# Four-layer graph network, 32 graphs: weights loaded and prepared layer by layer, and another order of each graph's steps

## What was changed

The loads are issued in another order, each layer's weights count on a semaphore of their own, and the raw weights lie in other buffers (`tprob[3]`, `h[3]`, `xs[3]`, `prob[3]`, vectors in `tprob[1]`, `tprob[2]`, `xs[3]`). The preparation is cut into pieces with times of their own in the plans of four engines: ScalarE casts the high parts, VectorE makes the two attention columns and the low parts of layers 0 and 1, GpSimd the low parts of layer 3 and of the convolutions, and TensorE turns the second matrix among the first graph's steps. All four plans have new times, and the graphs start 61.17 apart in the plans instead of 61.45.

```diff
-PREPARE = [(12.0, 'gat_weights'), (30.0, 'conv_weights')]
+PE_PREPARE = [(38.82, 'w1t', 0)]
+ACT_PREPARE = [(31.42, 'hi0', 0), (47.11, 'hi1', 0), (57.36, 'hi3', 0), (61.86, 'ch', 0), (61.88, 'ch', 1), (61.90, 'ch', 2), (61.92, 'ch', 3)]
+DVE_PREPARE = [(35.99, 'g0', 0), (47.35, 'g1', 0), (59.98, 'g3', 0)]
+POOL_PREPARE = [(61.85, 'lo3', 0), (75.55, 'cl', 0), (75.57, 'cl', 1), (75.59, 'cl', 2), (75.61, 'cl', 3)]
...
 DVE_PLAN = """
-    6.139:mk:0:0 6.149:mk:1:0 17.795:mk:2:0 25.318:st:0:0 26.801:av:0:0 26.872:st:0:1 27.269:av:0:1
-    33.579:nm:0:0 37.334:nm:0:1 48.829:lo:0:0 50.882:lo:0:1 60.216:qq:0:0 60.255:qq:0:1 68.392:qq:0:2
...
+    3.003:mk:0:0 8.232:mk:1:0 16.626:st:0:0 25.040:av:0:0 25.317:st:0:1 26.172:mk:2:0 26.523:av:0:1
+    31.521:nm:0:0 36.069:nm:0:1 44.804:lo:0:0 47.174:lo:0:1 60.004:qq:0:0 63.817:qq:0:1 65.481:qq:0:2
...
+            load_x(0, 0)
+            load_w(w0_raw, gat_w[0], w0_in)
+            load_a(0, w0_in)
             load_adj(0, 0)
-            load_x(0, 0)
-            for i, a in enumerate(gat_a):
-                sp.dma_start(vectors[:, i, :], ...).then_inc(weights_in, DMA)
-            for i, w in enumerate((gat_w[0], gat_w[1], gat_w[2], conv_root[0], ...)):
-                sp.dma_start(raw(i), ...).then_inc(weights_in, DMA)
+            load_x(1, 0)
+            load_w(w1_raw, gat_w[1], w1_in)
+            load_a(1, w1_in)
+            load_adj(1, 0)
+            load_w(w3_raw, gat_w[2], w3_in)
+            load_a(2, w3_in)
+            load_x(2, 0)
+            for i, w in enumerate((conv_root[0], conv_rel[0][1], conv_root[1], conv_rel[1][1])):
+                load_w(wc_raw[i], w, wc_in)
             for c in range(2):
                 sp.dma_start(bias[:, c, :], ...)
-                    .then_inc(weights_in, DMA)
-            load_adj(1, 0)
-            load_x(1, 0)
-            load_x(2, 0)
-            sp.wait_ge(weights_ready, N_SPLITS)
+                    .then_inc(wc_in, DMA)
             load_adj(2, 0)
+            sp.wait_ge(w3_ready, 2)
+            load_x(3, 0)
+            sp.wait_ge(wc_ready, 4)
             load_adj(3, 0)
-            load_x(3, 0)
...
 # ScalarE
+                if what == "hi0":
+                    act.wait_ge(w0_in, 2 * DMA)
+                    act.activation(wg_hi[0][:, :, 0:D], w0_raw, ACT.Copy).then_inc(hi_done, 1)
+                elif what == "hi1":
+                    act.wait_ge(w1_turned, 1)
+                    act.activation(wg_hi[1][:, :, 0:D], w1, ACT.Copy).then_inc(hi_done, 1)
...
 # VectorE
+                if what == "g0":
+                    dve.wait_ge(w0_in, 2 * DMA)
+                    turned_vectors(0, w0_raw, 0).then_inc(w0_ready, 1)
+                    dve.wait_ge(hi_done, 1)
+                    dve.tensor_tensor(wg_lo[0][:, :, 0:D], w0_raw, wg_hi[0][:, :, 0:D].bitcast(F32), ALU.subtract)\
+                        .then_inc(w0_ready, 1)
...
                 elif what == "nm":
-                    if i in (1, 2):
+                    if i == 0:
+                        dve.wait_ge(masks_ready[s], 3 * n + 3)
+                    elif i in (1, 2):
...
 # TensorE
-            pe.wait_ge(weights_in, 12 * DMA)
-            for k in range(K):
-                for o in range(K):
-                    mm = pe.transpose(ps[3][:, k, o * P:(o + 1) * P], raw(W1_RAW)[:, o, k * P:(k + 1) * P], ident[:])
-            mm.then_inc(w1_turned, 1)
+                if what == "w1t":
+                    pe.wait_ge(w1_in, 2 * DMA)
+                    for k in range(K):
+                        for o in range(K):
+                            mm = pe.transpose(ps[3][:, k, o * P:(o + 1) * P], w1_raw[:, o, k * P:(k + 1) * P], ident[:])
+                    mm.then_inc(w1_turned, 1)
...
                 elif what == "vl":
-                    if n == 0 and s == 0 and t == 0:
-                        pe.wait_ge(weights_ready, 2 * g + 2)
+                    if n == 0 and t == 0 and i == 0:
+                        pe.wait_ge(w0_ready, 2)
+                    if n == 0 and t == 0 and (i == 1 or s > 0):
+                        pe.wait_ge(w1_ready, 2)
+                    if n == 0 and t == 0 and (i == 3 or s > 1):
+                        pe.wait_ge(w3_ready, 2)
```

More of the change, by code:

```diff
@@ L19 @@
 GAT_OF_LAYER = {0: 0, 1: 1, 3: 2}
[L20 to L27, removed]
-PREPARE = [(12.0, 'gat_weights'), (30.0, 'conv_weights')]
-PE_PLAN = """
[L30 to L38, removed]
@@ new lines @@
+STARTS = [0.00, 61.17, 122.35, 183.52, 244.70, 305.87, 367.04, 428.22, 489.39, 550.56, 611.74, 672.91,
+          734.09, 795.26, 856.43, 917.61, 978.78, 1039.96, 1101.13, 1162.30, 1223.48, 1284.65, 1345.82,
+          1407.00, 1468.17, 1529.35, 1590.52, 1651.69, 1712.87, 1774.04, 1835.22, 1896.39]
+PE_PREPARE = [(38.82, 'w1t', 0)]
+ACT_PREPARE = [(31.42, 'hi0', 0), (47.11, 'hi1', 0), (57.36, 'hi3', 0), (61.86, 'ch', 0), (61.88, 'ch', 1), (61.90, 'ch', 2), (61.92, 'ch', 3)]
+DVE_PREPARE = [(35.99, 'g0', 0), (47.35, 'g1', 0), (59.98, 'g3', 0)]
@@ new lines @@
+POOL_PREPARE = [(61.85, 'lo3', 0), (75.55, 'cl', 0), (75.57, 'cl', 1), (75.59, 'cl', 2), (75.61, 'cl', 3)]
+PE_PLAN = """
+    36.922:tn:0:0 38.889:tn:0:1 44.804:vl:0:0 50.039:vl:0:1 51.774:vl:0:2 53.416:vl:0:3 55.943:ot:0:0
+    65.552:tr:0:0 69.252:pd:0:0 77.658:tr:0:1 81.296:pd:0:1 82.789:tr:0:2 86.307:pd:0:2 94.326:tr:0:3
+    98.366:pd:0:3 103.511:tn:1:0 115.336:tn:1:1 115.706:vl:1:0 118.571:vl:1:1 120.115:vl:1:2 123.576:vl:1:3
+    125.558:ot:1:0 132.839:tr:1:0 135.075:pd:1:0 138.111:tr:1:1 139.538:tr:1:2 140.990:pd:1:1 142.905:tr:1:3
+    143.131:pd:1:2 144.075:pd:1:3 145.390:pp:0:0 152.028:pp:0:1 153.827:tn:2:0 155.370:tn:2:1 159.063:wc:0:0
+    159.557:wc:0:1 164.528:wc:0:2 164.800:wc:0:3 168.516:ag:0:0 169.437:ag:0:1 172.913:ag:0:2 175.093:ag:0:3
+    176.801:tn:3:0 179.619:tn:3:1 179.835:wc:1:0 182.556:wc:1:1 185.433:wc:1:2 188.882:wc:1:3 192.003:ag:1:0
+    196.084:ag:1:1 197.673:ag:1:2 199.474:ag:1:3 204.695:tn:4:0 206.401:tn:4:1 207.438:vl:3:0 212.098:vl:3:1
+    214.067:vl:3:2 215.732:vl:3:3 217.754:ot:3:0 228.927:pd:3:0 230.384:pd:3:1 237.587:pd:3:2 240.132:pd:3:3
@@ L39 @@
 """
 ACT_PLAN = """
[L41 to L50, removed]
@@ L51 @@
-    228.365:ex:3:2 228.375:ex:3:3 241.245:ox:3:0 241.255:ox:3:1 243.887:ox:3:2 249.692:ox:3:3
+    42.294:hi:0:0 43.321:hi:0:1 47.390:cp:0:0 52.812:cp:0:1 54.959:cp:0:2 54.960:cp:0:3 57.389:pr:0:0
+    60.478:pr:0:1 61.861:ex:0:0 63.422:pr:0:2 65.949:pr:0:3 67.686:tp:0:0 75.539:ex:0:1 76.725:ro:0:0
+    79.925:tp:0:1 80.478:ex:0:2 83.146:ro:0:1 86.307:tp:0:2 90.823:ex:0:3 91.071:ro:0:2 94.817:tp:0:3
+    103.511:ro:0:3 106.256:hi:1:0 117.422:hi:1:1 119.873:cp:1:0 122.666:cp:1:1 123.658:cp:1:2 125.174:cp:1:3
@@ new lines @@
+    128.569:pr:1:0 129.424:pr:1:1 130.953:ex:1:0 131.660:pr:1:2 131.661:pr:1:3 132.840:tp:1:0 135.916:ex:1:1
+    137.595:ex:1:2 138.111:tp:1:1 142.697:ex:1:3 142.905:tp:1:2 143.131:tp:1:3 152.028:pt:0:0 153.132:pt:0:1
+    153.827:hi:2:0 155.757:hi:2:1 159.063:yh:0:0 164.800:yh:0:1 167.316:yh:0:2 167.548:yh:0:3 175.458:ce:0:0
+    178.860:ce:0:1 179.374:hi:3:0 180.740:hi:3:1 183.891:yh:1:0 186.185:yh:1:1 189.367:yh:1:2 190.349:yh:1:3
+    197.486:ce:1:0 201.225:ce:1:1 206.404:hi:4:0 212.098:hi:4:1 213.357:cp:3:0 214.024:cp:3:1 214.780:cp:3:2
@@ L52 @@
+    215.732:cp:3:3 218.759:pr:3:0 219.153:pr:3:1 221.586:pr:3:2 222.794:ex:3:0 224.288:pr:3:3 224.395:ex:3:1
+    227.286:ex:3:2 227.500:ex:3:3 228.927:ox:3:0 231.318:ox:3:1 241.261:ox:3:2 241.262:ox:3:3
 """
 DVE_PLAN = """
-    6.139:mk:0:0 6.149:mk:1:0 17.795:mk:2:0 25.318:st:0:0 26.801:av:0:0 26.872:st:0:1 27.269:av:0:1
-    33.579:nm:0:0 37.334:nm:0:1 48.829:lo:0:0 50.882:lo:0:1 60.216:qq:0:0 60.255:qq:0:1 68.392:qq:0:2
-    69.556:iv:0:0 79.624:qq:0:3 83.209:iv:0:1 84.958:iv:0:2 93.461:iv:0:3 100.098:st:1:0 100.270:av:1:0
@@ L57 @@
[L57 to L66, removed]
@@ L67 @@
-    227.929:sc:3:0 230.647:sc:3:1 231.803:iv:3:2 232.786:sc:3:2 233.093:iv:3:3 233.103:sc:3:3 241.255:oc:3:0
-    241.265:om:3:0 241.620:oc:3:1 242.991:om:3:1 247.423:oc:3:2 247.433:om:3:2 249.702:oc:3:3 257.889:om:3:3
+    3.003:mk:0:0 8.232:mk:1:0 16.626:st:0:0 25.040:av:0:0 25.317:st:0:1 26.172:mk:2:0 26.523:av:0:1
+    31.521:nm:0:0 36.069:nm:0:1 44.804:lo:0:0 47.174:lo:0:1 60.004:qq:0:0 63.817:qq:0:1 65.481:qq:0:2
+    65.949:qq:0:3 70.024:iv:0:0 80.170:iv:0:1 83.394:iv:0:2 93.437:st:1:0 95.263:av:1:0 97.086:iv:0:3
@@ new lines @@
+    100.738:nm:1:0 109.415:st:1:1 109.416:av:1:1 110.136:lo:1:0 114.069:nm:1:1 117.463:lo:1:1 128.569:qq:1:0
+    130.403:qq:1:1 133.484:qq:1:2 135.060:iv:1:0 136.100:qq:1:3 136.291:iv:1:1 138.461:xo:1:0 141.760:xo:1:1
+    142.063:iv:1:2 142.207:st:2:0 143.320:xo:1:2 145.505:av:2:0 145.973:iv:1:3 150.853:xo:1:3 151.134:st:2:1
+    151.464:av:2:1 151.792:nm:2:0 153.149:nm:2:1 154.072:lo:2:0 155.828:lo:2:1 159.658:yl:0:0 164.800:yl:0:1
+    168.516:yl:0:2 168.517:yl:0:3 170.800:dg:0:0 170.831:uu:0:0 171.825:dg:0:1 172.414:uu:0:1 172.918:dg:0:2
@@ new lines @@
```

(156 more changed lines are left out.)

## The program it belongs to

```python
# attention (layers 0, 1, 3; in layer 1 W is used turned, in layer 3 softmax goes over the other axis)
Wh = h @ W
e = leaky_relu((Wh @ a[:F])[:, :, None] + (Wh @ a[F:])[:, None, :], 0.2)
att = softmax(where(adj > 0, e, very_low))       # layer 1: adj == 0 is masked
x = x + act(att @ Wh)                            # relu, none, elu
# layer 2, twice: elu(h @ w_root + b + (mask.T @ h / degree) @ w_rel[1]), mask = (adj == 1)
```

## Baseline

| what | value |
|---|---|
| median of 3 executions | 2006.24 us (2005.59 to 2007.92) |
| profiled execution, its own time | 2006.87 us |
| its span in the profile | 2005.1 us |
| TensorE busy (matmul) | 1919.1 us, 96% |
| VectorE busy | 1677.9 us, 84% |
| ScalarE busy | 1252.9 us, 62% |
| GpSimd busy | 561.4 us, 28% |
| DMA, share of 16 engines | 10.7%, 70.00 MB |
| TensorE's share of the chain that ended last | 93% |

### Its profile

The page is one execution under the profiler, slowest core; times in us unless marked ns, Lnnn a source line. Parts: engine busy times, 40 slices in busy tenths (PEclk is TensorE's granted clock), DMA queues, the critical chain, the costliest instruction groups (busy, mean ns, idle before and its releaser), DMA issues.

```text
span 2005.1 us, 35716 instructions
## 1 busy us (share of the span) xinstructions
PE 1919.1 (96%) x12164; PEld 1718.7 (86%) x12164; DVE 1677.9 (84%) x4941; ACT 1252.9 (62%) x2817; POOL 561.4 (28%) x910
## 2 busy tenths in 40 slices
PE   2899999999999999999999999999999999999985
PEld 1788988888988888988888888889898889898874
DVE  5688888888888898888898888898888988888874
ACT  1566666766666766666675666676666676666652
POOL 0222233332223332223333223333223333222211
PEclk9999999999999999999999999999999999999997
DMA  5001010111010111101011101011101011100000
GB/s 183 1 1 43 26 39 22 43 43 43 33 33 22 43 43 43 41 24 34 31 43 43 43 22 43 23 43 43 43 22 43 22 43 43 43 33 12 11 12 21
DMA packets 53490, 72.28 MB, mean 36 GB/s; under 512 B 1728, under 2 KB 36544, under 8 KB 53312
## 3 DMA queue, kind: packets, MB, share of 16 engines
q1 hardware_dynamic: 53312, 70.00, 10.7%
HBM read 53.22 MB, written 16.78 MB: 35 GB/s over the span
## 4 chain that ended last, share of the span: by engine, by line
PE 93%; DVE 3%; ACT 1%; issue 1%; SPq 0%; POOL 0%; DMA 0%; POOLq 0%; DVEq 0%; ACTq 0%
PE ps L538 23%; PE ps L548 11%; PE ps L465 10%; PE ps L467 10%; PE ps L466 10%; PE ps L499 7%; PE ps L586 7%; PE ps L589 6%; PE ps L526 5%; PE ps L518 2%; PE ps L560 1%; DVE prob L440 1%; DMA bias<-L_gnn_b 0%; ACT prob L281 0%; DVE degree L432 0%
## 5 line engine op out<-in xcount | busy, mean ns | idle before, releaser
L538 PE MATMUL ps<-h,tprob 128*128 128x256 f32 x2048 | 495.3, 384 | 9.6 <-ACT tprob L294 6.0
L538 PEld LDWEIGHTS ps<-h,tprob 128*128 128x128 f32 x2048 | 373.1, 190 | 78.2 <-DVE xs L422 23.7
L274 ACT ACTIVATE ht_hi<-ps 128x512 fp32r<-128x512 f32 x320 | 192.9, 603 | 191.8 <-PE ps L499 188.5
L266 POOL TENSOR_TENSOR xs<-xs,tprob 128x256 f32<-128x256 f32 x128 | 108.3, 846 | 691.2 <-DVE tprob L459 691.2
L413 DVE CUSTOM_DVE_ANT_0 prob<-prob,pen 128x512 f32<-128x512 f32 x384 | 270.2, 722 | 25.6 <-ACT prob L281 25.2
L285 ACT ACTIVATE prob<-prob,neg_max 128x512 f32<-128x512 f32 x384 | 279.3, 734 | 2.0 <-DVE neg_max L413 2.0
L278 ACT ACTIVATE h<-ps 128x258 f32<-128x258 f32 x384 | 148.8, 388 | 194.0 <-PE ps L467 190.0
L281 ACT ACTIVATE prob<-ps,h 128x512 f32<-128x512 f32 x384 | 258.9, 701 | 4.0 <-PE ps L518 2.2
L465 PE MATMUL ps<-wg_hi,ht_hi 128*128 128x258 f32 x768 | 250.3, 326 | 6.6 <-DVE ht_lo L401 4.8
L548 PE MATMUL ps<-h,prob 128*128 128x256 f32 x1024 | 243.6, 381 | 6.0 <-DVE h L452 6.0
L294 ACT ACTIVATE tprob<-ps 128x512 f32<-128x512 f32 x256 | 154.2, 602 | 129.1 <-PE ps L526 129.0
(11 more groups left out here) (75 smaller groups left out, 3786.2 us busy)
## 6 DMA issues: line engine op xcount, KB each, us to landing
prob<-adj SPq DMA_DIRECT2D x32, 1024.0 KB, 5.2
xs<-x SPq DMA_DIRECT2D x32, 512.0 KB, 3.9
out<-xs SPq DMA_DIRECT2D x32, 512.0 KB, 2.9
prob<-L_gnn_a SPq DMA_DIRECT2D x3, 256.0 KB, 7.8
...
```

Of the source, the lines that this page charges most:

```text
L274: act.activation(ht_hi[s][:, 2 * t:2 * t + 2, 0:D], ps[s][:, t, :].rearrange("p (q d) -> p q d", q=2), ACT.Copy if i == 3 else ACT.Relu).t ...
L538: mm = pe.matmul(ps[s][:, 0, 0:D], tprob[s][:, j * P:(j + 1) * P], h[s][:, j, 0:D], start=(j == 0), stop=(j == T - 1))
```

## On the chip

Change in run time: -1.5%.

The changed kernel takes 1976.6 us (median of 4, 1976.41 to 1978.32); the kernel before, timed beside it, 2006.4 us. The ratio is 0.9853, 95% interval 0.9836 to 0.987: 29.8 us less.

A forecast was written before the change was run, and what follows sets the result against it. TensorE was taken as the bound, its work unchanged, so only its idle time could move the end. From 2006.2 us, 15 at the start and 2 in the steady part gave 1989, between 1979 and 1999 eight times in ten.

The forecast's parts named there:

- the new order of steps: Steady part: the new order can gain little, as waits total 10 us; 2 us taken there.
- the new preparation: Start of the kernel: first product 18 us earlier, less 3 for casts and turning the second matrix, leaving 15 us.
- The start: Before the first graph: the first product with weights starts near 20 us instead of 38.24, 18 us earlier.
- the landing of the loads: Start: x, one weight matrix, its vectors and the first adj, 2 MB at 250 GB/s, land near 9 us.
- VectorE's list: Before the first product: masks 3.6, statistics 1.6, normalisation 1.4, first layer's columns and low part 3.0, rows' low part 0.7; 10.3 us.
- 15 us of the 18: Start: 3 us taken off for casts in ScalarE's order and the second matrix's turning in TensorE's, leaving 15.
- two waits ahead of the first graph: TensorE before the change: 17.1 us for all twelve weight loads, then 17.4 for normalised rows, as VectorE prepares every weight first.
- for the end nothing: Last 46 us, where the last graph runs alone with 23.6 us idle: no gain taken from the new order.
- the 10 us of recorded idle time: TensorE's waits in the steady part, 10.1 us between 245 and 1900; only 2 us of gain was taken there.

## Looking back

### Why the prediction missed its range

**What happened.** The kernel went from 2006.4 to 1976.6 us, 29.8 less; forecast were 17 less, with a range that ended at 1979. The main cause is the new order of steps on the four engines, which gave the larger part of the gain: with the new order alone the kernel took 1989.3 us beside 2006.1 (16.8 less), where the forecast had 2. The rest is the new preparation: with it alone the kernel took 1993.5 (12.6 less), where the forecast had 15. Together they give 29.4.

**The start was read nearly rightly.** The prediction put the first product with weights near 20 us instead of 38.24, from VectorE's list of work; it starts at 20.36. Of the two terms behind that, the landing of the loads was put too early (near 9 us, from 2 MB at 250 GB/s, which is 8 and not 9; the first adj landed at 10.18), and VectorE's list, 10.3 us, was right (it ran without a gap from 10.18 to the product at 20.36). The prediction kept 15 us of the 18. The next mark, the first product with turned probabilities, came at 32.81 instead of 48.62, 15.8 earlier; the end of the first graph came 14.0 earlier with both changes, and with the preparation alone the whole kernel gained 12.6. So the 15 us, taken as the worth of the preparation, were some 2 us too many.

**What it said of the loads was the lesser half.** It named two waits ahead of the first graph, 17.1 us for the loads and 17.4 for VectorE. With loads issued in the old order, and the preparation waiting for the last of them, the changed kernel took 1975.7 us, no more than with the new loads. What the preparation gained, it gained by VectorE's order, in which all preparation had stood ahead of the normalisation. (New loads with the old preparation were not tried.) Once masks, statistics and normalisation run while the weights still land, the late landing costs the first product 1.2 us and the end nothing.

**The casts on other engines give a small part.** With all of them back on VectorE the changed kernel took 1980.3 us, 3.7 more. They are not free where they stand either: while GpSimd makes the low parts, VectorE's step on the scores takes 1.75 us instead of 0.69, and a mask 2.28 instead of 1.23. The Trainium skill, "SBUF — State Buffer", section "Who interferes with whom", says that a VectorE instruction with two inputs in SBUF contends with a GpSimd instruction that reads SBUF. The trace agrees for the scores, which have two such inputs: 1.75 against 0.69 us is a factor of 2.5.

**The step that failed** is this one: "The new order of steps can gain little in the steady part, where waits total 10 us; I take 2 there, for the end nothing." It measured 16.8 us in place of 2. In the changed kernel 11.5 us come from 27 graphs at 59.29 us instead of 59.72, and 4.8 from the last four graphs and the end (some 1.6 of them by work done earlier). Three things were wrong in it. First, the 10 us of recorded idle time were nearly all to be had: for the same 10262 products idle time fell from 9.19 to 1.75 us. Second, they were not the whole room: busy time fell by 4.1 us as well, because a product is recorded for 0.28 us where the next can start after 0.12, so that a short wait hides in it. Third, "for the end nothing" had no ground: with the new order alone the last part took 214.5 us instead of 220.1, some 4 us less for the same work, and the preparation alone left it at 220.0.

**What sets the pace, and what stays open.** The two waits per graph that showed best in the old order were removed one by one, by moving one and two of TensorE's steps. The kernel took 2007.3 and 2008.4 us beside 2007.2, at 59.71 us a graph as before, and in place of each a wait showed at another product, behind a step of VectorE. So these two waits are not the cause but the place where it shows. Nor does TensorE's own work explain the difference: both orders have the same products, and pass from one kind of product to another some 58 times a graph. From the distances of starts in products back to back (0.11 us for 128x128 in f32, 0.12 for 128x258 in fp32r, 0.22 for 128x256 in f32, 0.23 for 128x512) a graph's products come to some 58 us, as an estimate. The kernels take 1.8 us a graph more than that before and 1.4 after, a part of which may be the price of those passages. Recorded as idle are only 0.34 us a graph before and 0.06 after, so the new order has not used up the room either.

The reading that fits is that, with fixed orders on four engines, a ring of waits through them sets the pace, and TensorE waits somewhere for what the ring is longer than its own work. It is argued, not shown: the releasers of the waits point to VectorE, but which of its steps, or ScalarE's, close the ring was not tried, nor which engine's new order did it. That the new orders, taken together, shorten the turn is shown: with the new order alone it was 59.23 us a graph instead of 59.72.
